# Two feed-forward layers around an attention: work reordered ahead of both norms, the last head pair divided on VectorE, two down products moved behind the last units

### Which function is being tuned?

```python
# x: (2, 1024, 256); _layernorm without scale or shift
x = x + 0.5 * ffn(_layernorm(x))
x = x + attention(_layernorm(x))        # 16 heads of 16, q/k/v/o with rank-16 updates
x = x + 0.5 * ffn(_layernorm(x))

# ffn(x): a gated MLP plus product-key experts
queries = (x @ W_q).reshape(2, n, 64)
routing = einsum('tnd,tdk->tnk', queries, keys)      # 64 keys in each half
# top 8 of each half, top 8 of the 64 pair sums -> 8 of 512 experts
ew = silu(einsum('nh,nkh->nk', x, down_embed[indices])) * softmax(scores)
out = (silu(x @ gate_w) * (x @ up_w)) @ down_w + einsum('nk,nkh->nh', ew, up_embed[indices])
```

### What was edited?

Weights and norm of layer 0: `gate0` too is subtracted by DVE (`ON_VECTOR`). ACT rounds gate0 and up0 ahead of the norm's first `high_parts`. DVE's list from the first normalize on is written anew: the gate0 subtraction behind the first two pairs, pair 3 normalized ahead of the up0 subtraction, the second `look(3)` behind all `low_parts`. POOL subtracts its pieces in steps of 128 x 256 (`subtract_in_steps`) and waits with gate1 until pair 4 is normalized. Pairs 4 and 5 are normalized behind `unit(0)` and `unit(1)` on DVE, and their turns, high parts, low parts and rows stand one unit later. `rows_product(3)` stands behind unit 0 on PE. The loads of x's other two quarters stand ahead of late0.

Outside attention and layer 1: the weight update of the output projection stands ahead of the last `turn_out`; DVE divides the last head pair, straight from PSUM, where ACT copied and POOL divided. `OUTPUTS_AHEAD` is 14. DVE adds the tiles of the second half first and makes their statistics later, around the norm's steps. At the end of layer 1 `DOWNS_BEHIND` = 2 leaves `down(44)` and `down(45)` out of the loop and puts them behind unit 47.

```diff
-    ON_VECTOR = "up0"
+    ON_VECTOR = ("gate0", "up0")
...
+    def subtract_in_steps(self, pool, piece):
+
+        hi, lo = self.views(piece)
+        raw = self.raw[piece]
+        steps = [(slice(i * DIM, (i + 1) * DIM),) for i in range(2)]
+        if not piece.startswith("late"):
+            steps = [(k,) + at for k in range(KT) for at in steps]
+        pool.wait_ge(self.hi_done, self.PIECES.index(piece) + 1)
+        for at in steps:
+            part = (slice(None),) + at
+            step = pool.tensor_tensor(lo[part], raw[part], hi[part].bitcast(F32), ALU.subtract)
+        step.then_inc(self.lo_done, 1)
...
+    DOWNS_BEHIND = 0 if first else 2
...
-        OUTPUTS_AHEAD = 12
+        OUTPUTS_AHEAD = 14
...
-        TURN_AT = {0: 4, 1: 5, 8: 6, 9: 7}
-        ROWS_AT = {3: 4, 4: 5, 10: 6, 11: 7}
+        TURN_AT = {1: 4, 2: 5, 8: 6, 9: 7}
+        ROWS_AT = {4: 4, 5: 5, 10: 6, 11: 7}
...
-                for piece in PIECES[:6]:
+                for piece in PIECES[:2]:
                     weights.load(sp, dram, piece)
                 load_x(1)
                 load_x(3)
+                for piece in PIECES[2:6]:
+                    weights.load(sp, dram, piece)
...
                 project.update_on_tensor(pe, mix_ps[:, 1, :])
+                attn["turn_last"](pe)
...
-                if u >= DOWN_LAG:
+                if DOWN_LAG <= u < UNITS_ALL - DOWNS_BEHIND:
...
             if first:
-                split("gate0")
                 split("late0")
             deviations_on_gpsimd(pool, n, power, lambda a: tiles_across(a, 1), 1)
             if first:
+                pool.wait_ge(n.xn_done, (EARLY_PAIRS + 1) * PAIR_TILES)
                 split("gate1")
...
+                attn["divide_last"](v)
...
+                for i in (8, 9, 10):
+                    add(i)
+                normalize(0)
+                normalize(1)
+                add(11)
+                look_at(8)
+                add(12)
+                normalize(2)
+                low_parts(0)
...
+                v.reciprocal(inverse[:, par, :, :], sums[:, :, :, HD]).then_inc(inverted, 1)
```

More of the change, by code:

```diff
@@ L669, in output @@
                         project.product_on_tensor(pe, i - 1, output_bank(i - 1))
-                for i in range(OUTPUTS_AHEAD + 1):
+                for i in range(OUTPUTS_AHEAD):
                     output(i)
             turn(0)
+            if not first:
+                output(OUTPUTS_AHEAD)
             for j in range(1, EARLY_PAIRS):
-                if not first:
+                turn(j)
+                if not first and OUTPUTS_AHEAD + j <= TILES:
                     output(OUTPUTS_AHEAD + j)
-                    if j == EARLY_PAIRS - 1:
-                        output(TILES)
-                turn(j)
                 rows_product(j - 1)
-            rows_product(EARLY_PAIRS - 1)
-            if not first:
+            if first:
+                pe.wait_ge(n.lo_done, EARLY_PAIRS)
+            else:
+                rows_product(EARLY_PAIRS - 1)
                 pe.wait_ge(project.x_done, TILES)
@@ L685, in _ @@
                 unit(u)
+                if first and u == 0:
+                    rows_product(EARLY_PAIRS - 1)
                 if u in TURN_AT:
@@ L708, in _ @@
                     proj.product_on_tensor(pe, m, up_ps[:, m, :])
-            for u in range(UNITS_ALL - DOWN_LAG, UNITS_ALL):
+            for u in range(UNITS_ALL - DOWN_LAG - DOWNS_BEHIND, UNITS_ALL):
                 down(u)
@@ L764, in _ @@
                                ACT.Copy).then_inc(fold_out, 1)
+                for piece in weights.ON_VECTOR:
+                    weights.round_on_scalar(act, piece)
             else:
@@ L780, in _ @@
             high_parts(0)
[L781 to L792 removed]
+            for j in range(1, EARLY_PAIRS):
+                if not first and OUTPUTS_AHEAD + j <= TILES:
+                    output(OUTPUTS_AHEAD + j)
+                high_parts(j)
+                if first and j == 2:
+                    weights.round_on_scalar(act, PIECES[2])
+                routes_out(j - 1)
+            if first:
+                weights.round_on_scalar(act, PIECES[3])
+            else:
+                routes_out(EARLY_PAIRS - 1)
             for u in range(UNITS_ALL):
                 gate_tanh(u)
+                if first and u == 0:
+                    routes_out(EARLY_PAIRS - 1)
                 if step_beside(u, (2, 4)) is not None:
@@ L913, in score_keys @@
                 v.wait_ge(rows_out, j + 1)
-                if first and j == 0:
-                    v.wait_ge(weights.lo_done, weights.order_on_gpsimd("gate0") + 1)
                 pair_sums(c, jp, 0)
```

116 lines of the change are left out of this document (68 added, 48 removed).

### What did one profiled run look like?

One profiled execution on the slowest core, in us unless ns is written; L12 is line 12 of the kernel. 1 busy time (PEld: TensorE's weight loads), 2 busy tenths in 40 slices (PEclk: granted clock), 3 DMA queues, 4 the chain that ended last, 5 costly groups with the idle time before them and its releaser, 6 DMA issues.

```text
span 828.2 us, 14423 instructions
## 1 busy us (share of the span) xinstructions
PE 794.1 (96%) x5424; PEld 538.2 (65%) x5424; DVE 664.6 (80%) x1221; ACT 472.3 (57%) x929; POOL 154.7 (19%) x173
## 2 busy tenths in 40 slices
PE   4799999999999999999999999999979999999996
PEld 4687888887876544444444444444468788888885
DVE  5898878787779999999999999992168786776854
ACT  3444333242342599899999999999654342332322
POOL 2441202011111023332222222222200201020200
PEclk9999999999999999999999999999999999999999
DMA  8017300000040332223333222311000000000000
GB/s 279 26 40 293 127 1 1 1 1 1 1 73 17 54 65 40 40 40 91 91 91 94 43 46 46 122 53 67 0 1 1 1 1 26 0 27 1 9 17 26
DMA packets 18598, 40.45 MB, mean 49 GB/s; under 512 B 4641, under 2 KB 12129, under 8 KB 16481
## 3 DMA queue, kind: packets, MB, share of 16 engines
q1 hardware_dynamic: 18336, 39.14, 18.0%
q10 hardware_dynamic: 192, 0.39, 0.2%
HBM read 16.29 MB, written 10.49 MB: 32 GB/s over the span
## 4 chain that ended last, share of the span: by engine, by line
PE 90%; DVE 4%; ACT 2%; issue 1%; DMA 1%; POOL 0%; SPq 0%; DVEq 0%; ACTq 0%
PE front_ps L1463 16%; PE front_ps L1446 11%; PE max_ps L1408 9%; PE ffn_gate_ps L48 5%; PE ffn_gate_ps L50 5%; PE ffn_out_ps L634 5%; PE ffn_gate_ps L49 5%; PE ffn_out_ps L636 5%; PE ffn_out_ps L635 5%; PE ffn_up_ps L50 4%; PE ffn_up_ps L48 4%; PE ffn_up_ps L49 4%; PE ffn_mix_ps L618 2%; PE ffn_up_ps L366 1%; DVE norm_xn L137 1%
## 5 line engine op out<-in xcount | busy, mean ns | idle before, releaser
L1618 DVE TENSOR_REDUCE maxima<-max_ps 128x1 f32<-128x512 f32 (+1 forms) x384 | 303.6, 861 | 6.5 <-PE max_ps L1408 4.7
L1555 ACT ACTIVATE probs<-front_ps 128x512 f32<-128x512 f32 x512 | 267.2, 599 | 27.5 <-PE front_ps L1446 22.9
L745 ACT ACTIVATE ffn_tanh<-ffn_gate_ps 128x512 f32<-128x512 f32 x96 | 57.4, 598 | 217.3 <-PE ffn_gate_ps L50 217.3
L1463 PE MATMUL front_ps<-probs,values 128*32 128x256 f32 x2048 | 150.1, 388 | 0.6 <-ACT probs L1555 0.4
L979 DVE SCALAR_TENSOR_TENSOR ffn_gated<-ffn_tanh,ffn_gate_ps 128x512 f32<-128x512 f32 x96 | 65.7, 685 | 75.7 <-ACT ffn_tanh L745 75.7
L1368 POOL TENSOR_TENSOR inverse_sum<-turned,minus_one 128x16 f32<-128x16 f32 x16 | 46.6, 2913 | 255.2 <-ACT turned L1567 255.2
L1463 PEld LDWEIGHTS front_ps<-probs,values 128*32 128x32 f32 x2048 | 47.0, 108 | 68.4 <-issue 55.9
L1446 PE MATMUL front_ps<-q_stack,k_stack 49*128 49x512 f32 x256 | 86.7, 437 | 1.1 <-ACT attn_out L1176 0.7
L1408 PE MATMUL max_ps<-ffn_xlo,ffn_xhi 48*128 48x512 f32 x256 | 87.3, 437 | 0.0
L1446 PE MATMUL front_ps<-ffn_xhi,ffn_xlo 49*128 49x512 f32 x256 | 85.5, 444 | 0.0
L1408 PE MATMUL max_ps<-k_stack,q_stack 48*128 48x512 f32 x256 | 83.2, 446 | 0.0
(11 more groups left out here) (185 smaller groups left out, 1262.9 us busy)
## 6 DMA issues: line engine op xcount, KB each, us to landing
split_weights<-block SPq DMA_DIRECT2D x8, 1024.0 KB, 10.3
block<-split_weights SPq DMA_DIRECT2D x8, 1024.0 KB, 4.9
q_stack<-block SPq DMA_DIRECT2D x48, 64.0 KB, 2.3
ffn_xhi<-block SPq DMA_DIRECT2D x48, 64.0 KB, 2.3
ffn_xlo<-block SPq DMA_DIRECT2D x48, 64.0 KB, 2.3
k_stack<-block SPq DMA_DIRECT2D x42, 64.0 KB, 2.3
x_sb<-in_x SPq DMA_DIRECT2D x4, 512.0 KB, 7.3
out<-x_sb SPq DMA_DIRECT2D x4, 512.0 KB, 2.9
```

The source lines that it names most:

```text
L1463: mm = pe.matmul(mixed_ps[strip:strip + STRIP, at:at + HALF // 2], values[g % SLOTS][:, kt, j, :], probs[:, (g * KEY_TILES + kt) % PROBS, ...
L1555: act.activation(probs[:, tile % PROBS, j, half * HALF:(half + 1) * HALF], score_ps[:, n % RING, :], ACT.Exp, scale=SCORE_SCALE).then_inc( ...
L1618: v.reduce_max(maxima[:, g % 2, m // 2, m % 2, heads], max_ps[:, m % 2, heads, :], axis=AXIS_X).then_inc(unit_max, 1)
```

### How fast was the old version?

| | |
|---|---|
| median of 3 runs | 830.67 us (829.05 to 833.60) |
| the profiled execution, as timed | 830.01 us |
| its span in the profile | 828.2 us |
| granted TensorE clock, mean | 0.994 |
| PE busy, DVE busy, ACT busy, POOL busy | 794.1, 664.6, 472.3, 154.7 us |

### What was predicted before the run?

PE, nine tenths of the chain, was taken as the bound, so gains come only where it waits or runs at half rate. 6.2 + 7.7 + 1.0 = 14.9 us off the profiled 830.0 gave 815.1 us, range 811.0 to 820.5.

### What happened to the run time?

New time over old: 0.985, so faster.

The changed kernel takes 817.9 us in the median of four runs (814.88 to 819.04), the kernel before 829.9 in the same comparison: a ratio of 0.985, 95% interval 0.981 to 0.988. The profiled execution is the shortest of the four, 814.88 us with a span of 813.1 and a mean granted clock of 0.999. The other three, at 817.5 to 819.0, have 0.993 to 0.994, and experiment 1 is about that difference.

A forecast was written before the change was run, and what follows sets the result against it.

The forecast's parts named there:

- Part 1: Front of layer 0, up to the first expert turn: 6.2 us gained, bounds 3.1 and 8.5.
- The wait of POOL: Layer 0, POOL holding gate1 until pair 4 is normalized: costs nothing, with 5 us of cover.
- Part 2: From the attention to unit 0 of layer 1, around the second norm: 7.7 us gained, bounds 4 and 8.7.
- half clock: Output projection, product 0 to product 7: PE at full clock instead of half speed, 1.8 us gained.
- product 7 to unit 0: Output projection's product 7 to layer 1's first unit: PE's stillness and restarts removed, 5.2 us gained, bounds 3.0 and 5.6.
- the new wait at `down(0)`: First down of layer 1: a new wait of about 1 us, set against an old one; net 0.3 us lost.
- Part 3: Kernel's end: two downs behind unit 47 fill the last down's wait, 1.0 us gained, bounds 0.7 and 1.1.
- Rival 2: The half clock after the attention comes again: 816.9 us; chance 0.3, shared with Rival 1.
- Rival 1: Layer 0, units 1 to 5: DVE waits for all POOL steps; 818.2 us; chance 0.3, shared with Rival 2.
- rivals 3: Better: no wait on POOL's steps, statistics out of the way, no ACT remainder; 18.3 us gained, 811.7 us; chance 0.13.
- 4: Front of layer 0: ACT stands waiting for up0, so the front's gain is gone; 821.3 us; chance 0.04.
- 5: Slower than before: half speed stays through the units; four eat the 14.9 us, six give 840; chance 0.03.

The follow-up runs named there:

- experiment 1: The changed kernel timed again with no edit: median 817.67 us, ratio 0.9846 to the kernel before.
- experiment 2: The changed kernel with layer 0's front put back as before the change: median 824.66 us, ratio 0.9925 to the kernel before.
- Experiment 11: The changed kernel without POOL's wait for pair 4 in front of gate1's steps: median 817.41 us, ratio 0.9835 to the kernel before.
- experiment 3: The changed kernel with the old order from the attention's end to layer 1 (second norm undone): median 824.54 us, ratio 0.9927 to the kernel before.
- Experiment 6: The changed kernel with each tile's statistics directly behind its sum in layer 1: median 815.85 us, ratio 0.9805 to the kernel before.
- experiment 12: The kernel of Experiment 6 with 12 output tiles ahead of the norm's first turn instead of 14: median 821.03 us, ratio 0.9859 to the kernel before.
- experiment 7: The changed kernel with all downs two units behind to layer 1's end (DOWNS_BEHIND 0): median 819.23 us, ratio 0.9843 to the kernel before.
- experiment 4: The changed kernel with POOL subtracting each weight piece whole, not in steps: median 818.93 us, ratio 0.9862 to the kernel before.
- experiment 5: The changed kernel with the last head pair's old way back (turn before weight update, POOL divides): median 819.82 us, ratio 0.9843 to the kernel before.
- experiment 9: The kernel of Experiment 6 with late6 and late7 rounded and subtracted beside units 8 and 9: median 815.13 us, ratio 0.9797 to the kernel before.

### Why was the prediction right, and where it was not?

**Part 1: 6.2 predicted, 6.3 measured** (6.3 again in experiment 2, and up to 7.3 by the other traces with this front). Unit 0 was to come at 22.2 and came at 21.92; the expert turn was to come at 59.1 + 1.6 = 60.7 and came at 60.64. Its signs are there: pair 2's turn right behind the rows at 16.81, no hole, no half speed near 33. Waiting for POOL's steps was put at 1.8 us of VectorE's time; its rows show 2.1, on pair 5, a low part and, of `score_keys`, one instruction (L947) where I had counted three. On PE it appears as waits of 0.28, 0.50 and 0.68 us, 1.5 in all, near the 1.6 I took. My working took the slow matmuls at the start, 2.08 us for a pair's rows, as given; since their end moves from run to run, the agreement to a tenth of a us is luck. The 1.33 us for the clipped weights stayed; I had not promised them.

**The wait of POOL: "so nothing".** It costs nothing, as argued. But I priced it only as a cost. Experiment 11 shows that it gives 1.2 us, since without it the steps start beside pair 4's normalization and the chain to pair 5 slips by 2.20 us.

**Part 2: 7.7 predicted, 7.2 measured**, and 7.0 in experiment 3. Its terms: first product 1.0 against 1.1; half clock 1.8 against 1.65; product 7 to unit 0 5.2 against 5.13; the new wait at `down(0)` 0.3 against 0.7. The last is the mis-sized term. Its causes I had named, among them "four more statistics, in front of `unit(0)` on DVE", but set against the old wait for pair 4, and of that there was less to save. Experiment 6 measures it from the other side: without those statistics the same stretch is 1.4 us shorter, at no cost in front of unit 0. So the later statistics were not needed. Of my two reasons for the predicted 5.2 us, more tiles ahead and a tile behind each turn, experiment 12 gives the first 4.6 of the measured 5.13, with VectorE's list unchanged, and leaves 0.5 for the second and all else.

**Part 3: 1.0 against 1.1**, with experiment 7 at 1.1.

**The half clock.** Rival 2 did not come true in any of the eleven profiled runs with the new end of the attention. Rival 1 (all steps waited for, 818.2) did not either; experiment 4 shows that even whole pieces cost 1.3 us, not 3.1. The signs of rivals 3, 4 and 5 appear nowhere.

**The sum: 815.1 against 814.88 in the profiled execution, 817.9 in the median.** The working was made against one trace and hit that trace's counterpart, closer than its parts deserve: part 2 gave 0.5 less than I summed, parts 1 and 3 each 0.1 more, and 0.5 came from inside the attention, which was no term of mine. That they cancel is luck. It missed the median by 2.8 us, in range (the medians differ by 12.0 us in that comparison and by 14.5 in experiment 1's, since the kernel before had 829.9 in the one and 832.2 in the other), because I wrote that the profiled execution "lies 0.7 under the median of the runs shown" and took this for all that lies between the two. The missing term is some 3.1 us of half speed in the attention, in TensorE's work that the change leaves alone, present in one trace of a kernel and absent in the next. That the slower runs of the first comparison had it is inferred from their clock; only their kernel's traces in other runs show it. I had no row that showed it. The granted clock of single runs would have shown that it varies: in the comparisons the kernel before ranges from 0.985 (835.7 us) to 0.997 (828.0).

The 0.5 us between the first expert turn and the last mix lie inside the attention. PE's waits there hold 0.4 us for a DMA (`q_stack<-max_rows`) in the trace before and none in the trace after. The change did not aim at it, and the traces of experiments 1, 5 and 7 have it again (0.4, 1.0 and 0.8 us), so it comes and goes.

### What carries over to other kernels?

Where VectorE and GpSimd both read SBUF, cut the GpSimd work into short steps and hold its start back until the normalization that others wait for has passed: here whole pieces cost 1.3 us and an unguarded start 1.2. Put enough independent TensorE work ahead of a chain through two other engines, and check that VectorE's list does not tie a step of the chain to work that is still to come: two tiles moved ahead gave 4.6 us, 2.6 of them at such ties. Order on the engine that feeds it is worth checking for what it delays after the place it was made for; experiments 6 and 9, with statistics behind each sum and two weight pieces rounded later, take 815.85 and 815.13 us and beat the changed kernel by 1.8 and 2.5 us of median, over separate comparisons, and by 1.4 and 2.0 us at the places of their edits.
